# 32-bit exponentials weigh 32-bit values, VectorE masks three of four groups, high-by-high scores use 64 rows

## What was changed

The attention's values stay in 32 bits: they are loaded straight from the input into `vs` (a row of 64 values of a head at a time, 256 bytes), with no split and no scratch. The 32-bit E is the stationary operand of one 32-bit matmul where three 16-bit ones stood, so 8 instead of 24 a group. `plo` goes. In groups 0, 4, 8 and 12 TensorE still adds the mask; in the others VectorE multiplies E by the 0/1 mask in place, and the weighing waits for that. The inverted mask is stored for one group in four. The keys' halves are swapped in odd tiles. In slots with the graph layer, the high-by-high scores of two groups are made together by matmuls of 64 rows, rows 0 to 63 for even tiles and 64 to 127 for odd ones, and wait for the exponential of the group before; the second score matmul keeps 128 rows, and the low-by-low product falls away. In the attention-only slots the first matmul keeps 128 rows. The diff, cut to its core:

```diff
-            nmT = sb(main, "nmT", [P, NT, IB], BF16)
+            mT = sb(main, "mT", [P, NT, IB], BF16)
...
-            vs = sb(main, "vs", [P, NT, 2 * F1], F16)
+            vs = sb(main, "vs", [P, NT, F1], F32)
...
-            plo = sb(main, "plo", [P, 2, 2 * IB], F16)
...
+            def on_pe(g):
+
+                return g % 4 == 0
+
+            def em_before(g):
+                return sum(not on_pe(j) for j in range(g))
+
+            EM = em_before(GROUPS)
...
                     def load_vs(h, c):
-                        sp.dma_start(rows8(vs, c), v_d[h, :, c * 8 : (c + 1) * 8, :]).then_inc(vs_in[c], 16)
+                        sp.dma_start(rows8(vs, c)[:, :, 0:F], v_k[:, c * 8 : (c + 1) * 8, h * F : (h + 1) * F]).then_inc(vs_in[c], 16)
...
                     def store_strip(n):
-                        b, t = n // 2 // H + 1, n // 2 % H * 4 + n % 2 * 2
+                        b, g = n // 2 // H + 1, n // 2 % H * 2 + n % 2
                         sp.wait_ge(strip_made, n + 1)
-                        sp.dma_start(adjT_d[b, :, t : t + 2, :], strip[:]).then_inc(strip_out, 16)
-                        sp.wait_ge(strip_no_made, n + 1)
-                        sp.dma_start(nmT_d[b, :, t : t + 2, :], strip_no[:]).then_inc(strip_no_out, 16)
+                        sp.dma_start(adjT_d[b, :, 2 * g : 2 * g + 2, :], strip[:]).then_inc(strip_out, 16)
+                        if on_pe(g):
+                            sp.wait_ge(strip_no_made, n // 4 + 1)
+                            sp.dma_start(nmT_d[b, :, 2 * g : 2 * g + 2, :], strip_no[:]).then_inc(strip_no_out, 16)
...
-                    def load_nmT(s, c):
+                    def load_mT(s, c):
+
                         sp.wait_ge(s_ready, s.A * GROUPS + 2 * c + 2)
-                        sp.dma_start(rows4(nmT, c), nmT_d[s.ab + 1, :, c * 4 : (c + 1) * 4, :]).then_inc(nmT_in[c], 16)
+                        sp.wait_ge(em_done, s.A * EM + em_before(2 * c + 2))
+                        for g in (2 * c, 2 * c + 1):
+                            src = nmT_d if on_pe(g) else adjT_d
+                            sp.dma_start(mT[:, 2 * g : 2 * g + 2, :], src[s.ab + 1, :, 2 * g : 2 * g + 2, :]).then_inc(mT_in[c], 16)
+
+                    def copy_mask(g):
+
+                        sp.dma_start(mT[:, 2 * g : 2 * g + 2, :], adjT[:, 2 * g : 2 * g + 2, :]).then_inc(m0_in, 16)
...
-                    def store_v(j):
-                        sp.wait_ge(v_lo, 2 * j + 2)
-                        sp.dma_start(v_d[:, :, 2 * j : 2 * j + 2, :].rearrange("h p t c -> p h t c"), vv[:, j % 2]).then_inc(vv_out[j % 2], 16)
...
-                    def kv_tile(t):
+                    def keys_split(t):
 
                         src = k_s[:, t % 2, :].rearrange("p (h f) -> p h f", h=H)
+                        hi, lo = kk[:, t % RING, :, t % 2, :], kk[:, t % RING, :, 1 - t % 2, :]
                         hold(k_in[t % 2], t // 2 * 16 + 16)
                         hold(kT_ps, t - RING + 1)
-                        nc.gpsimd.tensor_copy(kk[:, t % RING, :, 0, :], src).then_inc(k_hi, 1)
-                        vsrc = v_s[:, t % 2, :].rearrange("p (h f) -> p h f", h=H)
-                        hold(v_in[t % 2], t // 2 * 16 + 16)
-                        if t % 2 == 0:
-                            hold(vv_out[t // 2 % 2], t // 4 * 16)
-                        nc.gpsimd.tensor_copy(vv[:, t // 2 % 2, :, t % 2, 0:F], vsrc).then_inc(v_hi, 1)
+                        nc.gpsimd.tensor_copy(hi, src).then_inc(k_hi, 1)
                         hold(k_hi, t + 1)
-                        nc.gpsimd.tensor_tensor(kk[:, t % RING, :, 1, :], src, kk[:, t % RING, :, 0, :], ALU.subtract).then_inc(k_lo, 1)
-                        hold(v_hi, t + 1)
-                        nc.gpsimd.tensor_tensor(
-                            vv[:, t // 2 % 2, :, t % 2, F1 : F1 + F], vsrc, vv[:, t // 2 % 2, :, t % 2, 0:F], ALU.subtract
-                        ).then_inc(v_lo, 1)
+                        nc.gpsimd.tensor_tensor(lo, src, hi, ALU.subtract).then_inc(k_lo, 1)
...
-                    def scores(A, i, g, anew, block):
-                        m = A * GROUPS + g
+                    def scores_high(A, i, g):
+
                         if g == 0:
                             pe.wait_ge(qT_ready, A + 1)
-                            if isinstance(A, int) and A == 0:
-                                pe.wait_ge(nm0_made, 4)
                         if g % 4 == 0:
                             pe.wait_ge(kT_in[g // 4], A * 16 + 16)
-                        if anew and g % 2 == 0:
-                            pe.wait_ge(nmT_in[g // 2], block * 16)
-
-                        need(pe, e_ready, m - 1)
+
+                        need(pe, e_ready, A * GROUPS + g)
+                        for jt in range(2 * g, 2 * g + 4):
+                            t = jt % 2
+                            rows = slice(t * F, (t + 1) * F)
+                            dst = psS[jt // 2 % 2][:, t * IB : (t + 1) * IB]
+                            nc.tensor.matmul(dst, kT[rows, jt * P : (jt + 1) * P], qT[rows, i, t, :], start=True, stop=False)
+
+                    def scores(A, i, g, anew, block, paired):
+
+                        if paired and g % 2 == 0:
+                            scores_high(A, i, g)
+                        if not paired:
+                            if g == 0:
+                                pe.wait_ge(qT_ready, A + 1)
+                            if g % 4 == 0:
+                                pe.wait_ge(kT_in[g // 4], A * 16 + 16)
+                            need(pe, e_ready, A * GROUPS + g - 1)
+                        if g == 0 and isinstance(A, int) and A == 0:
+                            pe.wait_ge(nm0_made, 4)
+                        if anew and on_pe(g):
+                            pe.wait_ge(mT_in[g // 2], block * 32)
                         for t in range(2):
                             jt = 2 * g + t
                             dst = psS[g % 2][:, t * IB : (t + 1) * IB]
-                            for kind in range(2):
-                                nc.tensor.matmul(dst, kT[:, jt * P : (jt + 1) * P], qT[:, i, kind, :], start=(kind == 0), stop=False)
-                            last = nc.tensor.matmul(dst, maskI[:], nmT[:, jt, :], start=False, stop=True)
+                            if not paired:
+                                nc.tensor.matmul(dst, kT[:, jt * P : (jt + 1) * P], qT[:, i, t, :], start=True, stop=False)
+                            last = nc.tensor.matmul(dst, kT[:, jt * P : (jt + 1) * P], qT[:, i, 1 - t, :], start=False, stop=not on_pe(g))
+                            if on_pe(g):
+                                last = nc.tensor.matmul(dst, maskI[:], mT[:, jt, :], start=False, stop=True)
                         last.then_inc(s_ready, 1)
...
-                        pe.wait_ge(plo_done, m + 1)
+                        if on_pe(g):
+                            pe.wait_ge(e_ready, m + 1)
+                        else:
+                            pe.wait_ge(em_done, s.A * EM + em_before(g + 1))
                         for t in range(2):
                             jt = 2 * g + t
                             for r in range(SUB):
                                 at = slice(t * IB + r * P, t * IB + (r + 1) * P)
-                                for n, (w, half) in enumerate(((Ehi[:, g % RING, at], 0), (Ehi[:, g % RING, at], 1), (plo[:, g % 2, at], 0))):
-                                    last = nc.tensor.matmul(
-                                        psO[:, r, :], w, vs[:, jt, half * F1 : (half + 1) * F1],
-                                        start=(jt == 0 and r == 0 and n == 0), stop=(jt == NT - 1), skip_group_check=True,
-                                    )
+                                last = nc.tensor.matmul(
+                                    psO[:, r, :], E[:, g % RING, at], vs[:, jt, :],
+                                    start=(jt == 0 and r == 0), stop=(jt == NT - 1), skip_group_check=True,
+                                )
                         last.then_inc(pv_done, 1)
...
                             if s.att and k + 2 < GROUPS:
-                                scores(s.A, s.i, k + 2, s.masked_anew, s.ab)
+                                scores(s.A, s.i, k + 2, s.masked_anew, s.ab, s.gat)
                             if s.att_next and k + 2 >= GROUPS:
-                                scores(s.A + 1, 1 - s.i, k + 2 - GROUPS, s.next_masked_anew, s.ab + 1)
+                                scores(s.A + 1, 1 - s.i, k + 2 - GROUPS, s.next_masked_anew, s.ab + 1, s.gat)
...
-                    def low_part(s, g):
-                        m = s.A * GROUPS + g
-                        dve.wait_ge(e_ready, m + 1)
-                        need(dve, pv_done, m - 1)
-                        nc.vector.tensor_tensor(plo[:, g % 2, :], E[:, g % RING, :], Ehi[:, g % RING, :], ALU.subtract).then_inc(plo_done, 1)
+                    def masked(s, g):
```

(89 more changed lines are left out.)

## The program it belongs to

```python
# layer 0
hp = einsum('nd,hdf->hnf', x, W)
e = leaky_relu((hp . a_src)[:, :, None] + (hp . a_dst)[:, None, :], 0.2)
att = softmax(where(adj > 0, e, -9e15))
x = layernorm(x + elu(concat_heads(einsum('hij,hjf->hif', att, hp))))
# layer 1: q from x, k from x2, vv from v, each split into 8 heads of 64
scores = einsum('hnd,hmd->hnm', q * 64 ** -0.5, k)
attn = softmax(where(adj > 0, scores, -9e15))
x = layernorm(x + concat_heads(einsum('hnm,hmd->hnd', attn, vv)))
```

## The kernel as it stood

| | |
|---|---|
| time, median of 3 (lowest to highest) | 3765.45 us (3760.97 to 3766.09) |
| profiled execution, its own time / span | 3764.82 us / 3763.0 us |
| busy: TensorE matmul / VectorE / ScalarE / GpSimd | 3432.3 (91%) / 3149.0 (84%) / 2799.0 (74%) / 1542.3 us (41%) |
| `plo` (line 1206, VectorE) | x1024, mean 1305 ns |
| chain that ended last | TensorE 62%, issue 11%, ScalarE 8%, VectorE 6% |
| TensorE busy, 260 to 660 us / 660 to 3430 us / 3430 to 3763 us | 274.4 / 2681.1 / 310.1 us |
| granted TensorE clock, mean of the run | 0.967 of 2.4 GHz |

### One profiled run, no edit

One profiled execution on the slowest core, in us unless ns is written; L12 is line 12 of the kernel. 1 busy time (PEld: TensorE's weight loads), 2 busy tenths in 40 slices (PEclk: granted clock), 3 DMA queues, 4 the chain that ended last, 5 costly groups with the idle time before them and its releaser, 6 DMA issues.

```text
span 3763.0 us, 153825 instructions
## 1 busy us (share of the span) xinstructions
PE 3432.3 (91%) x65969; PEld 2598.6 (69%) x65969; DVE 3149.0 (84%) x3704; ACT 2799.0 (74%) x3757; POOL 1542.3 (41%) x1117
## 2 busy tenths in 40 slices
PE   4956667999999999999999999999999999999998
PEld 2446655777677776777677767777777767776665
DVE  4579997988898888889888898988988898886665
ACT  3456657888788887787888887887888887886655
POOL 3567773433443344334443353334433354223100
PEclk9977888999999999999999999999999999999999
DMA  5477884445444455445444554445544554323221
GB/s 181 142 229 220 228 246 132 142 134 186 155 159 139 150 161 167 146 135 183 153 155 135 174 160 155 147 140 171 174 146 135 176 164 144 96 84 95 80 67 47
DMA packets 314202, 567.61 MB, mean 151 GB/s; under 512 B 27656, under 2 KB 137736, under 8 KB 313480
## 3 DMA queue, kind: packets, MB, share of 16 engines
q1 hardware_dynamic: 313488, 557.41, 47.7%
HBM read 452.98 MB, written 104.33 MB: 148 GB/s over the span
## 4 chain that ended last, share of the span: by engine, by line
PE 62%; issue 11%; ACT 8%; DVE 6%; POOL 4%; DMA 1%; SPq 0%; ACTq 0%; DVEq 0%; POOLq 0%
PE ps_all L998 18%; PE ps_all L1015 18%; PE ps_all L1033 16%; PE ps_all L999 9%; ACT steps L1082 3%; DVE mpos L1194 3%; ACT E L1093 2%; DVE mneg L1200 1%; POOL qq L881 1%; PE ps_all L965 1%; DVE stats L1233 1%; DMA adjT_scratch<-strip 1%; POOL adj_n L787 1%; ACT qq L1135 1%; PE ps_all L977 1%
## 5 line engine op out<-in xcount | busy, mean ns | idle before, releaser
L1206 DVE TENSOR_TENSOR plo<-E 128x1024 f16<-128x1024 f32 x1024 | 1335.5, 1305 | 370.5 <-ACT E L1093 187.6
L1093 ACT ACTIVATE E<-ps_all,shift_h 128x1024 f32<-128x1024 f32 x1024 | 1140.8, 1114 | 578.2 <-PE ps_all L999 531.0
L1082 ACT ACTIVATE steps<-src_bc,dst_up 128x512 bf16<-128x512 f32 x2048 | 1353.7, 715 | 46.0 <-DVE mpos L1194 23.6
L998 PE MATMUL ps_all<-qT,kT 128*128 128x512 f16 x4096 | 1225.9, 381 | 41.1 <-ACT E L1093 28.2
L1194 DVE TENSOR_TENSOR mpos<-steps,adjT 128x1024 bf16<-128x1024 bf16 x1024 | 815.1, 796 | 107.4 <-ACT steps L1082 88.4
L1015 PEld LDWEIGHTS ps_all<-uw,mpos 128*128 128x128 bf16 x16384 | 649.7, 99 | 365.7 <-issue 101.2
L1033 PE MATMUL ps_all<-vs,E 128*128 128x65 f16 x16384 | 895.6, 194 | 6.1 <-DVE plo L1206 4.1
L1200 DVE TENSOR_TENSOR mneg<-adjT,mpos 128x1024 bf16<-128x1024 bf16 x1024 | 874.4, 854 | 5.5
L1033 PE MATMUL ps_all<-vs,plo 128*128 128x65 f16 x8192 | 861.9, 192 | 0.0
L1033 PEld LDWEIGHTS ps_all<-vs,E 128*128 128x128 bf16 x16384 | 809.3, 97 | 44.7 <-DVE plo L1206 5.2
L1015 PE MATMUL ps_all<-uw,mpos 128*128 128x65 f16 x16384 | 691.0, 196 | 145.1 <-DVE mpos L1194 129.1
(11 more groups left out here) (109 smaller groups left out, 2000.6 us busy)
## 6 DMA issues: line engine op xcount, KB each, us to landing
uw<-uw_scratch SPq DMA_DIRECT2D x256, 520.0 KB, 3.8
vs<-v_scratch SPq DMA_DIRECT2D x256, 260.0 KB, 4.1
kT<-kT_scratch SPq DMA_DIRECT2D x256, 256.0 KB, 3.3
adj_s<-in_adj_dram SPq DMA_DIRECT2D x119, 512.0 KB, 5.5
adjT_scratch<-strip SPq DMA_DIRECT2D x118, 256.0 KB, 4.7
nmT_scratch<-strip_no SPq DMA_DIRECT2D x118, 256.0 KB, 4.9
adjT<-adjT_scratch SPq DMA_DIRECT2D x56, 512.0 KB, 4.8
nmT<-nmT_scratch SPq DMA_DIRECT2D x56, 512.0 KB, 5.3
```

Source lines behind the costliest of these rows:

```text
L998: nc.tensor.matmul(dst, kT[:, jt * P : (jt + 1) * P], qT[:, i, kind, :], start=(kind == 0), stop=False)
L1082: last = act.activation(steps[:, p % RING, t, :], src_bc[:, s.i, :], ACT.Relu, bias=dst_up[:, jt, s.gh : s.gh + 1], scale=STEP_UP)
L1093: act.activation(E[:, g % RING, :], psS[g % 2], ACT.Exp, bias=shift_h[:, s.i : s.i + 1], scale=SCALE).then_inc(e_ready, 1)
L1206: nc.vector.tensor_tensor(plo[:, g % 2, :], E[:, g % RING, :], Ehi[:, g % RING, :], ALU.subtract).then_inc(plo_done, 1)
```

## A guess before measuring

TensorE was taken to set the pace, 3.01 us a joint group. Gains of 864 x 0.28 = 242 us, 160 x 0.07 = 11 and some 15 early, less a little for waits, made about 250 net: 3515 us, range 3380 to 3900.

## On the chip

Change in run time: +13.2%.

The kernel became slower: 4262.69 us, median of 4 runs (4259.92 to 4265.40), against 3765.77 us before, median of 4 beside them. The ratio is 1.1322, 95% interval 1.1302 to 1.1341. The profiled execution took 4262.16 us, its span is 4260.4 us. The mean granted clock was 0.979, against 0.967 before, so the loss is not one of the clock.

The account below looks back on a forecast made before the run.

Parts of the forecast that it names:

- two of the short ones: Weighing on TensorE: a 32-bit product costs two 63 ns transposes, 125 ns; 1.00 us a group against 0.75, 0.25 us lost.
- The other side: Weighing: 32-bit weight loads do not hide, 218 ns a product, 1.74 us a group, about 4260 us; slower had chance 0.28.
- the pairing: High-by-high scores in joint groups: if two 64-row matmuls run side by side, one 0.215 us slot a group is saved.
- the early stage: Before the joint stretch: some 15 us gained; the splitting of the values goes away in the graph-only stage.
- TensorE's savings: TensorE work removed per group in the joint stage: masks 0.32 us and a score slot 0.215 us, together 0.53 us.
- three of four mask pairs: Mask additions on TensorE: three of four pairs removed, 0.75 x 0.43 = 0.32 us a group saved.
- What the waits give back: High scores wait for an exponential one group later, which gives a little of the gain back; no separate size.
- VectorE and the value loads: VectorE trades its subtraction for a mask multiply in three of four groups and gets lighter; no time given, loads not priced.

## Afterwards

### Why the prediction was wrong

**What set the result.** The 32-bit weighing on TensorE, whose pace follows the weight columns and not the value columns, as it would if loading the weights set it. A product of a 128 x 128 block of 32-bit E with 65 value columns takes 226 ns, as two records of the trace 113 ns apart; with 130 columns the record took 117 ns, with 32 or 33 at the same clock 112 ns, but with 64 weight columns instead of 128 only 46 ns, and its weight load lasted 137 ns instead of 192. No run times a load by itself. Eight such products make 1.81 us a group, against 0.75 us for the 24 16-bit matmuls before, 1.06 us x 1024 groups = 1085 us more. With the weighing alone put back to 24 16-bit matmuls (on constant values) the changed kernel took 3399.4 us instead of 4262.7, 0.903 of the kernel before: it is this weighing alone that turns the gain into a loss.

**The step that failed.** The prediction charged a 32-bit product "two of the short ones, 125 ns, an estimate", from 32-bit transposes 63 ns apart at 16 columns, and so 0.25 us a group for the weighing. It measured 226 ns and 1.06 us. A transpose loads its weights in one record; the full product shows two, each with a weight load of 192 ns in the trace where that of a transpose has 136 or 141 and a 16-bit one 97 to 99. The long transposes, 16 in 1.81 us, stood 113 ns apart, which is just the pace of a record of the product; the short ones have as many weight columns, 128, but 16 rows for 128 and 16 moving columns for 128, so the number of weight columns alone does not fix the price of every 32-bit load. The price of the cheapest kin of the operation was used as its likeliest value. With 1.06 for 0.25 us over 1024 groups, 830 us, the forecast of 3515 us becomes 4345.

**The other side.** The prediction's own strongest way to a slower kernel, 218 ns a product because "32-bit weight loads do not hide", gave 4260 us, and 4262.7 was measured. Its price was right to 4%, and its cause as far as the runs show: the pace follows the weight columns, and twice the value columns cost only 4 ns a record. That the total fits so closely is partly luck, since the terms beside it were off in both directions: the pairing gave 87 us where 0.215 us in 864 groups is 186, the early stage 50 us where 15 were charged, and TensorE's idle time after the first exponential fell by 87 us (from 113 to 26), which no term had.

**TensorE's savings.** 0.53 us a group was charged, 0.32 for three of four mask pairs and 0.215 for the pairing. The masks came out somewhat above their price, the pairing at half of it: four 64-row matmuls take 0.54 us, and a break of 0.10 us stands in front of them, so 0.11 us a group are saved. Taking the pairing out of the changed kernel cost 87 us (4349.3 us). TensorE's busy time rose by 617 us where the weighing alone adds 1085, so the rest of the change saved 468 us; less the 87 of the pairing, some 380 us are left, most of them for the masks, which were not tried alone, against 0.32 x 1024 = 328. Of the 50 us between, 18 fell before the first exponential, where TensorE was busy for 386 instead of 404 us; the rest was not traced.

**The early stage.** Some 15 us were charged for it. The first exponential started at 572.1 instead of 621.7 us, 50 us earlier. The splitting of the values, which went away, is a likely reason; it was not tried alone.

**What the waits give back.** The paired scores wait for the exponential of one group later, and the prediction gave a little back for it. In the changed kernel hardly anything of it shows: TensorE is so long in a group that scores waited 21 us in all for exponentials, and its idle time fell by 119 us. With 16-bit weighing it shows: 134 us of such waits before the paired scores, and the pairing was then worth 40 us (3439.6 us without, 3399.4 with it).

**VectorE and the value loads.** As forecast, VectorE got lighter, 2719 against 3149 us, and little of it can show, because 83% of the chain that ended last lies on TensorE. The loads of values in pieces of 256 bytes, which the prediction did not price, do not stand among TensorE's waits.

The Trainium skill has two rules on this. "TensorE: Matmul & The Clock Gate", section "Weight-path perf modes — Fast Weight Load (FWL) and DoubleRow", says that the fast load of weights is used for 128 weight columns of a type other than 32-bit float; the trace agrees in direction, 192 against 97 to 99 ns for a load, but 64 columns of 32-bit weights, which that rule would give no fast load either, had a load of 137 ns and ran at 46 ns a record. "FP8 and Floating Point Precision", section "TensorE Precision Notes", says that a true 32-bit product takes four passes through the array; the trace shows two records for each product, and no run here shows passes within one.

### What to carry to other kernels

Count weight loads before columns: eight 32-bit products replaced 24 16-bit ones and took 2.4 times as long, because a record of a 32-bit product with 128 weight columns cost 112 to 117 ns whether 32 or 130 columns streamed behind it. Where 32-bit weights must stay, stream more columns per load, or try loads of 64 columns (here 241 us less, though with 4021.8 us still slower than the 3765.8 us of the kernel with 16-bit weights). And when the only price at hand is that of a cheaper kin, take it as a lower bound and let the chance of the dear case follow.

### What the runs showed of the hardware

Cutting 32-bit weights from 128 to 64 columns made a record 2.5 times as fast (113 to 46 ns), more than in proportion, and its weight load 137 instead of 192 ns long; why is open.

With 32 or 33 value columns for each 128-column load, the granted clock fell to 0.50 (1.2 GHz) for long stretches, 0.678 on the mean of the run, while TensorE's records covered 97% of the span; with 65 columns it was 0.979. Before one of its falls, at about 3023 us, the engine had run two such weighings of 3.57 and 3.67 us at a granted clock of 1.00, with 0.43 us of scores and 0.97 us of graph products between them and 0.54 us of paired scores behind; 16 graph products then took 0.90 us instead of 0.49. At the lower level a record of the weighing took 209 ns, at the upper 112. So a TensorE that is busy by its records does not always keep its clock.

```profile
3013.65 3.73 PE L1049 MATMUL ps_all<-vs,E 128*128 128x32 f32 x32
3017.22 0.60 PE L1010 MATMUL ps_all<-qT,kT 128*128 128x512 f16 x2
3017.66 0.65 PE L1028 MATMUL ps_all<-uw,mpos 128*128 128x65 f16 x16
3018.14 0.65 PE L1028 MATMUL ps_all<-uw,mneg 128*128 128x65 f16 x16
3018.63 3.73 PE L1049 MATMUL ps_all<-vs,E 128*128 128x32 f32 x32
3022.30 0.61 PE L989 MATMUL ps_all<-qT,kT 64*128 64x512 f16 x4
3022.84 0.87 PE L1010 MATMUL ps_all<-qT,kT 128*128 128x512 f16 x2
3023.50 1.09 PE L1028 MATMUL ps_all<-uw,mpos 128*128 128x65 f16 x16
3024.40 1.07 PE L1028 MATMUL ps_all<-uw,mneg 128*128 128x65 f16 x16
```

Between the 32-bit weighing with 128 weight columns and a set of 64-row matmuls stood a break of 0.10 us (1.91 us from the start of the weighing instead of 1.81). It is not a matter of 32 bits: with the weighing put back to 24 16-bit matmuls, 0.83 us instead of 0.73 passed from its start to a set of 64-row ones. With 64 weight columns the weighing took 1.47 us in front of either, and the break stood ahead of it, 0.59 us for the 16 graph products instead of 0.49.
